# Later weight loads, earlier stack loads, and the second layer's norms on another engine

## What was changed

Three things in the order of work, none in the arithmetic. In the SyncE queue a stage of expert weights is loaded at half step `2c - 10` where it was `2c - 12`; the four pieces of the next pair's stacks are loaded at half steps 5, 7, 9 and 11 of a pair where it was 6, 8, 10 and 12, and the mask one half step earlier. In the second layer the norm itself goes from VectorE to GpSimd, right behind the power, in the half step of the statistics where VectorE did it one half step later.

```diff
@@ SyncE @@
-                    if i == 1 and 1 <= n and n + 1 < B:
+                    if i == 0 and 1 <= n and n + 1 < B:
                         sp.wait_ge(s["max_done"], 16 * n)
                         load_mask(n + 1, (n + 1) % 2)
...
-                    if even and i == 6 and q + 1 < NPAIR:
+                    if even and i in (5, 7) and q + 1 < NPAIR:
                         sp.wait_ge(s["scores_done"], 8 * n)
-                        load_stacks(sp, 1 - par, q + 1, 0)
-                    if not even and i in (0, 2, 4) and q + 1 < NPAIR:
-                        load_stacks(sp, 1 - par, q + 1, 1 + i // 2)
-                    if i % 2 == 0 and 6 + g // 2 < 3 * NE:
-                        load_weight_stage(6 + g // 2)
+                        load_stacks(sp, 1 - par, q + 1, i // 2 - 2)
+                    if not even and i in (1, 3) and q + 1 < NPAIR:
+                        load_stacks(sp, 1 - par, q + 1, 2 + i // 2)
+                    if i % 2 == 0 and g and 5 + g // 2 < 3 * NE:
+                        load_weight_stage(5 + g // 2)
@@ GpSimd @@
-            def late_pow(t, kind):
+            def late_norm(t, kind):

                 pool.wait_ge(s[f"ln{3 + kind}_in"], t + 1)
-                pool.tensor_tensor(crs[:, kind, :], cve[:, kind, :], minus_half[:, 0:2], ALU.pow
-                                   ).then_inc(s[f"pow{3 + kind}_done"], 1)
+                st.link(pool.tensor_tensor(crs[:, kind, :], cve[:, kind, :], minus_half[:, 0:2], ALU.pow))
+                if t:
+                    pool.wait_ge(s[f"xn{3 + kind}T"], t)
+                for u in range(2):
+                    pool.tensor_scalar((xn3, xn4)[kind][:, u, :], x_res[:, 2 * t + u, :], cmv[:, kind, u, 0:1],
+                                       crs[:, kind, u:u + 1], ALU.subtract, ALU.mult).then_inc(s[f"xn{3 + kind}_ready"], 1)
...
                         if r == 4:
-                            late_pow(t, 1)
+                            late_norm(t, 1)
                         if r == -2:
-                            late_pow(t, 0)
+                            late_norm(t, 0)
@@ VectorE @@
-            def late_norm(t, kind):
-                dve.wait_ge(s[f"pow{3 + kind}_done"], t + 1)
-                if t:
-                    dve.wait_ge(s[f"xn{3 + kind}T"], t)
-                for u in range(2):
-                    dve.tensor_scalar((xn3, xn4)[kind][:, u, :], x_res[:, 2 * t + u, :], cmv[:, kind, u, 0:1],
-                                      crs[:, kind, u:u + 1], ALU.subtract, ALU.mult).then_inc(s[f"xn{3 + kind}_ready"], 1)
...
-                        elif r == -1:
-                            late_norm(t, 0)
...
-                        elif r == 5:
-                            late_norm(t, 1)
```

More of the change, by code:

```diff
@@ L146, in build @@
             c_exp pT_ready pT_done read_done xn4T xn4_hi xn4_split cx0_loaded cx1_loaded
-            d_yevac d_yT d_out xn3_ready xn4_ready xn3T cxT ln3_in ln4_in pow3_done pow4_done out0_stored out1_stored
+            d_yevac d_yT d_out xn3_ready xn4_ready xn3T cxT ln3_in ln4_in out0_stored out1_stored
             mask_m_loaded bd_ready""".split()
```

## What the kernel has to compute

```python
x = x + tanh(g_xattn[0]) * L0_xattn(layernorm(x), ctx, ctx, mask)   # 8 heads, 32 x 256 x 256 scores each
x = x + tanh(g_ffn[0])   * L0_ffn(layernorm(x))                     # 8 experts, all computed, weighted by top-p
x = x + tanh(g_xattn[1]) * L1_xattn(layernorm(x), ctx, mask2)       # one head
x = x + tanh(g_ffn[1])   * L1_ffn(layernorm(x))                     # 4 experts

def _layernorm(x, axis=-1, eps=1e-05):
    m = jnp.mean(x, axis=axis, keepdims=True)
    v = jnp.var(x, axis=axis, keepdims=True)
    return (x - m) / jnp.sqrt(v + eps)
```

## Baseline

| | |
|---|---|
| median of 3 runs | 874.48 us (869.98 to 880.75) |
| the profiled execution: time, span | 879.49 us, 877.8 us |
| TensorE matmul busy | 780.0 us, 89% |
| VectorE busy | 687.1 us, 78% |
| ScalarE busy | 596.3 us, 68% |
| GpSimd busy | 580.6 us, 66% |
| mean granted TensorE clock | 0.957 |
| transfers | 122.99 MB in 319541 packets, mean 140 GB/s |

### Profiler output for the unedited kernel

How to read it: one execution, slowest core, us unless ns; L and a number is a source line. 1 busy time by engine, 2 the same in 40 slices (tenths; PEclk the granted TensorE clock), 3 DMA queues, 4 the chain that set the end, 5 groups by cost and what they waited for, 6 DMA issues and landing times. The chain is left out here.

```text
span 877.8 us, 30099 instructions
## 1 busy us (share of the span) xinstructions
PE 780.0 (89%) x11511; PEld 724.0 (82%) x11511; DVE 687.1 (78%) x2385; ACT 596.3 (68%) x1298; POOL 580.6 (66%) x617
## 2 busy tenths in 40 slices
PE   3464689999999999999999989999999899888976
PEld 2343478999999998999999989999999898777875
DVE  3674778888787888888887868787888686798973
ACT  3365768878787877787787868787878673454442
POOL 4264646778778787879788868888878573222321
PEclk9855679999999999999999999999999999999999
DMA  6569999788878888789898978879798765110002
GB/s 229 164 139 207 244 199 227 139 151 140 163 141 151 154 146 153 145 151 148 154 154 153 157 129 143 159 152 150 139 157 135 129 109 146 49 50 26 25 2 97
DMA packets 319541, 122.99 MB, mean 140 GB/s; under 512 B 274717, under 2 KB 312613, under 8 KB 319397
## 3 DMA queue, kind: packets, MB, share of 16 engines
q1 hardware_dynamic: 318656, 120.53, 72.2%
q10 hardware_dynamic: 740, 0.54, 0.2%
HBM read 45.53 MB, written 8.39 MB: 61 GB/s over the span
## 5 line engine op out<-in xcount | busy, mean ns | idle before, releaser
L591 POOL TENSOR_TENSOR p_parts<-p,p_parts 128x512 f16<-128x512 f32 x256 | 296.6, 1159 | 134.0 <-ACT p_parts L706 118.3
L846 PE MATMUL psG<-xT,w_gu 128*128 128x128 f16 x3072 | 195.3, 221 | 6.6 <-DVE th_ga_h L1282 6.1
L583 POOL TENSOR_TENSOR hp_lo<-th_ga_h,hp_hi 128x512 f16<-128x512 f32 x136 | 157.6, 1159 | 57.9 <-ACT hp_hi L728 54.6
L846 PE MATMUL psU<-xT,w_gu 128*128 128x128 f16 x3072 | 192.5, 219 | 1.4 <-DVE th_ga_h L1290 1.3
L846 PEld LDWEIGHTS psG<-xT,w_gu 128*128 128x128 f16 x3072 | 178.2, 99 | 11.0 <-DVE th_ga_h L1282 9.0
L846 PE MATMUL psY<-w_dn,hp_hi 128*128 128x256 f16 x1024 | 182.5, 274 | 0.5 <-POOL hp_lo L583 0.5
L846 PEld LDWEIGHTS psU<-xT,w_gu 128*128 128x128 f16 x3072 | 175.8, 98 | 3.2 <-DVE th_ga_h L1290 2.6
L706 ACT ACTIVATE p_parts<-p 128x512 f16<-128x512 f32 x256 | 160.5, 627 | 6.9 <-DMA p_turn<-p_parts 6.2
L1206 DVE CUSTOM_DVE_ANT_0 ps<-ps,mask_in 128x256 f32<-128x256 f32 x256 | 104.2, 448 | 70.0 <-PE ps L846 69.4
L698 ACT ACTIVATE p<-ps,exp_bias 128x256 f32<-128x256 f32 x256 | 106.9, 469 | 64.9 <-DVE exp_bias L1210 63.9
L846 PE MATMUL psY<-w_dn,hp_lo 128*128 128x256 f16 x512 | 140.1, 274 | 0.0
(11 more groups left out here) (180 smaller groups left out, 1052.9 us busy)
## 6 DMA issues: line engine op xcount, KB each, us to landing
mask_in<-in_mask_Bx2048x_ff SPq DMA_DIRECT2D x32, 256.0 KB, 3.5
part_scratch<-parts SPq DMA_DIRECT2D x16, 384.0 KB, 4.1
q_stack<-part_scratch SPq DMA_DIRECT2D x62, 96.0 KB
k_stack<-part_scratch SPq DMA_DIRECT2D x62, 96.0 KB
stage<-in_L_ffn_gate_w SPq DMA_DIRECT2D x8, 512.0 KB, 5.1
stage<-in_L_ffn_up_w SPq DMA_DIRECT2D x8, 512.0 KB, 4.7
stage<-in_L_ffn_down_w SPq DMA_DIRECT2D x8, 512.0 KB, 4.4
p_turn<-p_parts SPq DMA_TRANSPOSE x256, 3.6
```

The lines of the kernel that those rows point to most:

```text
L583: pool.tensor_tensor(hp_lo[:, u % 2, :], hb32[:, u % 2, :], hp_hi[:, u % 2, :], ALU.subtract).then_inc(s["h_split"], 1)
L591: pool.tensor_tensor(p_parts[:, g % 4, 1, :, :], p32[:, g % 2, :, :], p_parts[:, g % 4, 0, :, :], ALU.subtract).then_inc(s["plo_done"], 1)
L846: return pe.matmul(out_, lhsT, rhs, start=start, stop=stop, skip_group_check=shares_bank)
```

## Expected

TensorE was taken to set the pace in the long middle. From 874.5 us, 11 (stacks), 2 (head) and 2 (norms) were taken off to 859.5, rounded up to 861 us for what other engines give back; range 850 to 871.

## Measured

The edit hardly moved the run time (-0.31%).

| | before | after |
|---|---|---|
| median | 876.15 us (20 runs, 869.98 to 880.75) | 872.71 us (20 runs, 870.54 to 876.43) |
| ratio after to before, 95% interval | | 0.9969 [0.9954, 0.9983] |
| profiled span | 877.8 us | 871.2 us |
| GpSimd busy | 580.6 us | 625.1 us |
| VectorE busy | 687.1 us | 674.1 us |

The kernel became 0.31% faster (0.17% to 0.46%), about 2.7 us. The forecast was 861 us with a range of 850 to 871; the time lies above the range.

What follows compares the result with a forecast made beforehand.

Steps and rivals of the forecast that it cites:

- the norms: Second layer: norms moved from VectorE (580 ns a tile) to GpSimd (about 695 ns), which has room; counted 2 us gain.
- The step on the stacks: Long middle: stack pieces one half step earlier land before the scores need them; 11 us counted of 14.7 us waits.
- The step on the start: Head: later weight loads no longer stop the queue for TensorE's transposes; 2 us counted of 14.1 us waits.
- case for the other side: Late weight stages stop TensorE about 1 us for each of 18, GpSimd norms delay queued work; near 882 us.

## Looking back

### Why the prediction was wrong

The forecast was 861 us (850 to 871), from -11 us for the stack waits, -2 us for the start, -2 us for the norms; measured 872.71 us, 0.31% faster. The direction was right, the size was not, and one term had the wrong sign.

The step that failed is the norms. The forecast took 695 ns for a 128x256 tile on GpSimd, from an instruction of another kind (one operation on two tensors), beside 580 ns on VectorE, and said that GpSimd "has room and starts right behind the power", for a gain of 2 us. The norm is one tensor with two scalars per row and two operations, and takes 1224 ns at the median (1417 ns on the mean from 740 us on), against 408 ns at the median on VectorE; the 580 ns was VectorE's mean, raised by rounds in which GpSimd ran beside it. Two tiles behind a power of 0.77 us take 3.2 us, and TensorE waits for them: 15.1 us in place of 5.1 us. With the norms moved alone the kernel took 889.43 us, 13.2 us over the kernel before on the same chip (1.52%). This is the main cause of the outcome: an effect of -16 us and one of +13 us stand against each other. The second layer, from its first power to the end, takes 133.1 us with the norms on VectorE and 146.6 us with them on GpSimd, in both kernels that have it so, wherever the loads stand. The 13.5 us divide into 4.8 us for the first norm of each round and 6.6 us for the second, the rest when both are there. Room on the engine did not help, the length behind the power counted: with the multiplication alone (932 ns per tile) 6.4 us of the 13.5 us came back. With the norms on ScalarE, at 594 ns per tile and with time to spare, 8.3 us were still lost; its queue stood 34.2 us waiting for its inputs, and the way through GpSimd and ScalarE is also about 0.9 us longer per norm, and which of the two costs more is open.

There were two further suspects. VectorE does hold up GpSimd's norm (tiles up to 2801 ns beside VectorE instructions with two SBUF inputs, 1267 ns with these gone), but only about 1 us hangs on it by the traces. The other is the clock, which comes with the new waits: it falls to 0.91 in three 20 us stretches. For the same 1398 matmuls of the second layer TensorE was idle 7.3 us longer and busy 6.2 us longer. With gaps filled at both norms two of the three stretches went back to 1.00, which brought 1.5 us of the span, net of the added transposes, and nothing that the medians show. The clock's own share, somewhere from 2 to 6 of the 13.5 us, is open.

The page GPSIMD Engine Reference of the Trainium skill, section "Engine selection", gives about twice VectorE's time for two-input elementwise work and roughly line rate for one input. This case does not agree for the form with one tensor input and scalars per row: 1224 ns against 408 ns is 3.0 times.

The step on the stacks had the right mechanism and too small a size. It counted 11 us of 14.7 us of waits; the stack and mask loads moved alone gave 860.57 us, 15.7 us under before. The waits did go (from 11.0 us to none behind 150 us). The rest is in part that the same work, from the 41st half step of the first layer to its last, shrank by 2 to 5 us more than the idle time did. Behind one wait of 2.25 us the granted clock was 0.59 for 3 us, but another execution with as many waits showed no such drop in 50 us stretches, so the cause of the rest is not settled. About half of the gain comes with the last piece alone (866.27 us); the other half needs the first three pieces or the mask to move too.

The step on the start, -2 us for weight loads that no longer hold the queue, was empty. The waits for the turned probabilities fell from 14.1 to 2.6 us, as the forecast expected, and 12.9 us of waits for the weights replaced them. The forecast named this price only in its case for the other side. The weight loads moved alone took 880.02 us (+0.39%), and beside the moved stacks they changed nothing (860.65 against 860.57 us).

The case for the other side (882 us, the gain of the stacks eaten by late stages and by norms that hold up GpSimd's queue) had the right opponents with the weights reversed: the stages did come late (12.9 us of waits) but cost little on balance, and the norms ate most.

The best kernel found is the one before with the stack and mask loads moved alone, 860.57 us, 1.9% under before.

### What to carry to other kernels

Price an operation on another engine from a row of the same kind of instruction (operands and number of operations), not from one of the same shape; where no row has it, put the whole unknown length on the chain in the range. An engine's free time says nothing about moving work to it if the result is awaited at once, or if its in-order queue must wait for the inputs. A small wait of the bottleneck engine in each period was worth its sum and somewhat more here, and a change in several parts is only known when each part is timed alone: here -1.9%, +1.5% and about 0 looked like -0.3%.

### What the runs showed of the hardware

- GpSimd, 128x256 fp32 from SBUF: one tensor with two scalars per row and two operations 1224 ns; with one scalar and one operation 932 ns; two tensors and one operation 695 ns. The form with one tensor is the slower one here.
- ScalarE's scale and bias on the same tile took 594 ns, VectorE's form 408 ns; two tiles on VectorE took 0.73 us, and 1.56 us when a two-tensor GpSimd instruction of 1.16 us started just before them.
- One wait of TensorE of 2.25 us in an otherwise full stretch was followed by about 3 us mostly at the lower clock level (24 matmuls in 2.12 us for 1.50 us); behind waits of 0.89 and 1.35 us, 1.3 us apart, 24 matmuls took 2.77 us; behind a single wait of 0.78 us they took 1.50 us.
- The second layer's 133 us repeat within 0.2 us in seven kernels, while the first 150 us, where the granted clock is 0.5 to 0.9 from 50 us on and the transfer engines are nearly full, move by some us between executions with equal programs there: the 41st half step began at 161.1 us and at 164.2 us.
